# Two input loads in place of five at the start of a cross-attention and FFN kernel

**Profiler page.** How to read it: one execution, slowest core, us unless ns; L and a number is a source line. 1 busy time by engine, 2 the same in 40 slices (tenths; PEclk the granted TensorE clock), 3 DMA queues, 4 the chain that set the end, 5 groups by cost and what they waited for, 6 DMA issues and landing times.

```text
span 81.0 us, 1404 instructions; the slowest of 8 cores (79.1 to 81.0 us)
## 1 busy us (share of the span) xinstructions
PE 66.2 (82%) x423; PEld 48.6 (60%) x423; DVE 65.4 (81%) x189; ACT 43.9 (54%) x117; POOL 47.3 (58%) x67
## 2 busy tenths in 40 slices
PE   5980299998999979999449999999887397797780
PEld 2310299987777768887349465455535276666570
DVE  3799133069999996799999999989999999999800
ACT  6022053934157874932476759557876355678540
POOL 7932006930077899999833007549999997488000
PEclk9999999999999999999965569999999999999999
DMA  0979999000000000000000000000000000101102
GB/s 23 263 99 202 354 334 315 34 0 0 0 0 4 8 0 0 0 0 8 0 4 0 0 0 0 0 0 4 0 0 0 0 4 8 65 0 65 64 1 65
DMA packets 1879, 3.90 MB, mean 48 GB/s; under 512 B 208, under 2 KB 976, under 8 KB 1872
## 3 DMA queue, kind: packets, MB, share of 16 engines
q1 hardware_dynamic: 1872, 3.81, 16.8%
HBM read 3.29 MB, written 0.52 MB: 47 GB/s over the span
## 4 chain that ended last, share of the span: by engine, by line
PE 38%; DVE 36%; DMA 9%; issue 9%; ACT 3%; SPq 2%; DVEq 0%
DMA ctx_T<-ctxT 9%; PE ps L1101 6%; PE ps L982 5%; PE ps L946 4%; PE ps L1020 4%; DVE hsz L848 4%; PE ps L953 4%; DVE hs L870 4%; DVE hy L863 4%; DVE hmax L842 3%; DVE h L836 3%; DVE C L746 3%; PE ps L938 2%; PE ps L1057 2%; PE ps L1037 2%
## 5 line engine op out<-in xcount | busy, mean ns | idle before, releaser
L982 PE MATMUL ps<-qbd,kTm 128*128 128x256 f32 x32 | 10.2, 472 | 0.0
L1057 PE MATMUL ps<-wT,xqT 128*128 128x352 f32 x16 | 6.9, 517 | 2.2 <-DVE h L836 2.1
L414 POOL TENSOR_TENSOR hg<-hs,hw 128x352 bf16<-128x352 f32 x7 | 7.3, 1041 | 2.2 <-DVE hs L870 2.1
L400 POOL TENSOR_TENSOR xg<-xs,xw 128x256 bf16<-128x256 f32 x4 | 3.0, 758 | 9.1 <-DVE xs L828 9.1
L982 PEld LDWEIGHTS ps<-qbd,kTm 128*128 128x128 f32 x32 | 7.5, 247 | 1.3
L1020 PE MATMUL ps<-vbd,C 128*64 128x34 f32 x128 | 5.2, 235 | 2.7 <-DVE C L746 2.7
L1094 PE MATMUL ps<-wdT,hqT 128*128 128x128 f32 x48 | 6.5, 278 | 1.0 <-ACT hqT L580 1.0
L1020 PEld LDWEIGHTS ps<-vbd,C 128*64 128x64 f32 x128 | 4.6, 148 | 4.0 <-DVE C L746 3.4
L863 DVE TENSOR_TENSOR hy<-h,hinv 128x352 f32<-128x352 f32 (+2 forms) x9 | 6.9, 775 | 0.1
L567 ACT ACTIVATE hsq<-hy 128x352 bf16<-128x352 f32 (+2 forms) x9 | 4.2, 464 | 5.1 <-DVE hy L863 4.9
L946 PE MATMUL ps<-wkv,ctx_T 128*128 128x32 f32 x16 | 3.8, 392 | 3.7 <-DMA ctx_T<-ctxT 3.7
(11 more groups left out here) (132 smaller groups left out, 183.8 us busy)
## 6 DMA issues: line engine op xcount, KB each, us to landing
cb<-c SPq DMA_DIRECT2D x1, 904.0 KB, 10.6
wall<-wts SPq DMA_DIRECT2D x1, 576.0 KB, 11.6
x_all<-x SPq DMA_DIRECT2D x2, 256.0 KB, 3.2
ctx_T<-ctxT SPq DMA_DIRECT2D x2, 256.0 KB, 7.4
v_raw<-v SPq DMA_DIRECT2D x1, 512.0 KB, 8.3
out<-out_sb SPq DMA_DIRECT2D x3, 128.0 KB, 1.8
pk<-pack SPq DMA_DIRECT2D x1, 195.0 KB, 5.7
out<-out_sb SPq DMA_DIRECT2D x2, 64.0 KB, 1.6
```

Of the source, the lines that this page charges most:

```text
L414: g.tensor_tensor(hg[t % RING][:, cut], hs[t % RING][:, cut], hw[t % RING][:, cut], ALU.subtract).then_inc(s_hg, 1)
L982: mm = te.matmul(LG[t][:, b2 * 256:(b2 + 1) * 256], kTm[:, b].rearrange("p h s -> p (h s)"), qbd[:, b].rearrange("p a s -> p (a s)"), star ...
L1057: te.matmul(GG[t][:, 0:I], xqT[:, t, :], wT[:, 0, 0:I], start=True, stop=True)
```

**Starting point.**

| what | value |
|---|---|
| measured time, median of 3 runs | 81.54 us (81.42 to 82.06) |
| span of the profiled execution, slowest core (core 0) | 81.0 us |
| spans of the 8 cores | 79.1 to 81.0 us |
| PE / DVE / ACT / POOL busy | 82% / 81% / 54% / 58% |
| core 0: first half of the context lands / `gsb` starts / span | 9.48 / 18.15 / 81.0 us |
| core 3: the same three | 8.58 / 17.25 / 79.6 us |
| issue to landing, median: `x` 3.2, `pk` 5.7, `ctx_T` 7.4, `v_raw` 8.3, `cb` 10.6, `wall` 11.6 us | |
| queue of the loads and stores: 1872 packets, 3.81 MB; under 2 KB 976 packets | |

**Task.**

```python
# q = layernorm(x), k = v = ctx, per sequence: S=64, E=128, 8 heads of 16
igate_preact = qkv @ igate_kernel + igate_bias        # qkv = concat(q, k, v)
fgate_preact = qkv @ fgate_kernel + fgate_bias
log_fg = log_sigmoid(fgate_preact); cs = cumsum(log_fg)
log_D = where(tril, cs[s] - cs[t] + igate[t], -inf)
D = exp(log_D - max(log_D))
C = (q @ k.T / sqrt(16)) * D
h = C / (max(abs(sum(C)), exp(-max_log_D)) + eps) @ v  # then a layernorm in each head
x1 = x + h
# FFN with blockwise FP4 quantised inputs and weights, I = 352
out = x1 + fp4_linear(silu(fp4_linear(xn, w_gate)) * fp4_linear(xn, w_up), w_down)
```

**Modification.**

`x` is loaded by one DMA of 128 rows of 4,096 bytes. The host puts the transposed context and the packed constants side by side, and one DMA of 128 rows of 5,656 bytes brings both. Each of the two has one semaphore; whoever waited for a half or for `pk` waits for the whole. The order of the computation on every engine is the same.

```diff
-        ctx_T = sb("ctx_T", [P, TOK])
+        ctxpk_sb = sb("ctxpk_sb", [P, TOK + PACK])
+        ctx_T, pk = ctxpk_sb[:, 0:TOK], ctxpk_sb[:, TOK:TOK + PACK]
         v_raw = sb("v_raw", [P, BC * A4, DH])
-        pk = sb("pk", [P, PACK])
...
         @block.sync
-            sp.dma_start(x_all[:, 0:4, :], x[:, 0:4, :]).then_inc(s_x[0], 16)
-            sp.dma_start(x_all[:, 4:8, :], x[:, 4:8, :]).then_inc(s_x[1], 16)
-            sp.dma_start(pk[:], pack).then_inc(s_pack, 16)
-            sp.dma_start(ctx_T[:, 0:TOK // 2], ctxT[:, 0:TOK // 2]).then_inc(s_ctx[0], 16)
-            sp.dma_start(ctx_T[:, TOK // 2:TOK], ctxT[:, TOK // 2:TOK]).then_inc(s_ctx[1], 16)
+            sp.dma_start(x_all[:], x).then_inc(s_x, 16)
+            sp.dma_start(ctxpk_sb[:], ctxpk).then_inc(s_ctxpk, 16)
...
-            pool.wait_ge(s_pack, 16)
+            pool.wait_ge(s_ctxpk, 16)
             g.tensor_tensor(wkv[:], gk[:, 1, :], gk[:, 2, :], ALU.add).then_inc(s_gw, 1)
...
             def ln1_stats(r):
-                dve.wait_ge(s_x[r], 16)
+                dve.wait_ge(s_x, 16)
...
                 pe.wait_ge(s_gw, 1)
                 for t in tiles:
-                    pe.wait_ge(s_ctx[2 * t // T], 16)
                     te.matmul(GKV[:, t * G2:(t + 1) * G2], ctx_T[:, t * P:(t + 1) * P], wkv[:], start=True, stop=True
```

More of the change, by code:

```diff
@@ L63, with xattn_ffn @@
 WARM = 11
-def xattn_ffn(nc, x, ctxT, v2, pack, c16, wts, out):
+def xattn_ffn(nc, x, ctxpk, v2, c16, wts, out):
     with ExitStack() as ctx:
@@ L194, in xattn_ffn @@
         DN = [ps[4 if t % 2 else 5][:, 0:P] for t in range(T)]
-        s_x = [sem(f"x_loaded{i}") for i in range(2)]
-        s_pack, s_c16 = sem("pack_loaded"), sem("bf16_constants_loaded")
-        s_ctx = [sem(f"ctxT_loaded{i}") for i in range(2)]
+        s_x, s_ctxpk, s_c16 = sem("x_loaded"), sem("ctxT_and_pack_loaded"), sem("bf16_constants_loaded")
         s_v2, s_w = sem("v_loaded"), sem("weights_loaded")
@@ L451, in mask_k @@
             def mask_k(h2):
[L453 to L456, removed]
+                act.wait_ge(s_ctxpk, 16)
+                a.activation(kTm[:, :, h2, :], ctx_T.rearrange("p (b s) -> p b s", s=S), ACT.Copy,
                              scale=head_mask[:, h2:h2 + 1]).then_inc(s_km, 1)
@@ L954, in gates_q @@
                               ).then_inc(s_gp, 1)
-            pe.wait_ge(s_pack, 16)
+            pe.wait_ge(s_ctxpk, 16)
             gates_kv(range(0, 4))
@@ L1170 @@
     wts[:, 6 * E:6 * E + I] = np.asarray(L0_ffn_w_down)
-    shared = {"pack": np.ascontiguousarray(pack), "c16": constants16(), "wts": wts.reshape(P, WB, BLK)}
+    shared = {"c16": constants16(), "wts": wts.reshape(P, WB, BLK)}
     in_maps = []
@@ L1177 @@
             "x": np.ascontiguousarray(xc.reshape(T, P, E).transpose(1, 0, 2)),
-            "ctxT": np.ascontiguousarray(cc.reshape(TOK, E).T),
+            "ctxpk": np.ascontiguousarray(np.concatenate([cc.reshape(TOK, E).T, pack], axis=1)),
             "v2": np.ascontiguousarray(cc.reshape(BC, S, A4, H2, DH).transpose(3, 1, 0, 2, 4)).reshape(P, BC * A4, DH),
@@ L1184 @@
     args = [nc.dram_tensor(n, in_maps[0][n].shape, mybir.dt.from_np(in_maps[0][n].dtype), kind="ExternalInput").ap()
-            for n in ("x", "ctxT", "v2", "pack", "c16", "wts")]
+            for n in ("x", "ctxpk", "v2", "c16", "wts")]
     out = nc.dram_tensor("out", (P, T, E), F32, kind="ExternalOutput").ap()
```

**Effect.** The edit cost 0.64% of the run time.

| | kernel before | changed kernel |
|---|---|---|
| median | 82.06 us (20 runs, 81.33 to 82.95) | 82.32 us (20 runs, 81.93 to 83.01) |
| ratio to the kernel before | 1 | 1.0064, 95% interval 1.0041 to 1.0087 |
| span of the slowest core, profiled execution | 81.0 us (core 0) | 81.0 us (core 4) |
| slowest core / mean of the cores, averaged over runs | 80.01 / 79.30 and 80.26 / 79.43 us (20 and 17 runs, beside the experiments) | 80.59 / 79.56 us |
| queue of loads and stores | 1872 packets | 1440 packets |

By the ratio the change costs 0.64%, or 0.0064 x 82.06 = 0.53 us; the two medians alone lie 0.26 us apart. Ratios and core averages use fast runs only, which leaves out 9 of the 29 executions of the kernel before that stood beside the first four experiments, so a ratio here isn't the quotient of two medians.

The account below looks back on a forecast made before the run. The loads bound the start: 8.0 + 0.35 + 8.67 = 17.0 us for the gate sum, 1.1 us earlier, or some 0.4 us if v stays. It took 0.85 us, predicting 80.7 us, range 79.5 to 82.1.

Parts of the forecast that it names:

- The end hangs on the gate sum, and the gate sum on TensorE's start: Start of the kernel: context landing at 9.48 us, then TensorE's 8.67 us path to the gate sum at 18.15 us.
- Fewer, longer loads fill the hole in the queues between 4 and 7 us: Load queues: three fewer loads and completions, same bytes; about half of the low-rate stretch between 4 and 7 us goes.
- The joint load lands near 8.0 us on the slowest core, against 9.48 for the first half: Loads: context and constants together land near 8.0 us, giving a gate sum at 17.0 us, 1.1 us earlier.
- The addition comes into the path and costs 0.35 us: GpSimd adds the gate weights only after the landing: 0.25 us of work and a handover, about 0.35 us.
- A second path, through v, holds the gate sum back: Reduction of v, centring, copy: gate sum not before 17.77 us, or 16.8 if v lands about 1 us sooner.
- Normalising all of x at once costs nothing: Normalising x starts later, waiting for all of x, but its result has over 3 us of slack before the transposes.
- The slower side: landing at 10.1 us and 82.4 us: Joint load no faster in bytes, lands at 10.1 us; TensorE 0.9 us later, 82.4 us; slower by over 1%: 0.19.

Follow-up runs that it names:

- the first four experiments: Against the kernel before: x alone by one DMA, 0.9943; joint load alone, 1.0145; changed kernel without the addition ahead of TensorE, 1.0040; with joint load cut in two, 0.9975.
- all seven kernels: The kernel before, the changed kernel (1.0064), the first four experiments' kernels, and x alone by one DMA with TensorE waiting for both context halves (1.0046).

**Why the prediction was wrong.**

The main cause: the joint load makes TensorE's first products, which before needed the constants and the first half of the context, wait for the whole context. Two runs show it. With x loaded by one DMA and every other load as it was, the kernel took 81.36 us, a ratio of 0.9943 to the kernel before. With the same loads, but TensorE's first products waiting for both halves of the context, it took 82.31 us, a ratio of 1.0046: 0.0103 x 82 = 0.84 us for the wait alone, and the two intervals (0.9916 to 0.9970, 1.0012 to 1.0081) lie apart. The two ran on different chips, on which the kernel before took 81.97 and 82.09 us. That wait outweighs what the change gains.

The way from the kernel before to the changed one in four steps, as differences of ratios: x by one DMA -0.57%; TensorE's wait for both halves +1.03%; joining constants and context into one load, without the addition in the way, -0.06%; the addition behind the joint load +0.24%. They add up to +0.64% because each is the difference of two neighbouring kernels, so the sum proves nothing. Only the first two are clear of the noise: the intervals of the kernels beside the last two overlap.

Point by point:

- *The end hangs on the gate sum, and the gate sum on TensorE's start.* Right. On all 16 cores of the two profiles a core ends 62.3 to 62.9 us after its gate sum starts, and on the slowest core of both kernels the sum starts 8.54 us after TensorE (9.61 to 18.15 us, 10.05 to 18.59).
- *Fewer, longer loads fill the hole in the queues between 4 and 7 us.* Right in direction, wrong in which part does it. The whole context was used 1.25 us sooner in the mean. With x alone by one DMA and the other rows as they were, it was already 1.03 us sooner (9.74 to 8.71), and the kernel took 81.36 us, a gain of 0.0057 x 82 = 0.47 us. The joint load brought another 0.22 us in the profiles' mean (8.71 to 8.49) and none that the times resolve: 82.07 us with it and without the addition in the way (ratio 1.0040), 82.31 us with five other loads and the wait for both halves (1.0046).
- *The joint load lands near 8.0 us on the slowest core, against 9.48 for the first half.* This is the step that failed. It lands at 9.47 us there, in the mean of the cores near 8.4. The forecast took 2.1 us off the arrival of the whole context (10.1 us, where the second half had landed, to 8.0); the runs show 1.25 us in the mean of the cores and 0.77 on the latest (first use 10.40 to 9.63). The 9.48 us of before was the landing of a half; the joint load also carries the other half, which was used only at 10.20 us on that core. TensorE used to start 0.97 us ahead of the first use of the whole context, in the mean of the cores (8.77 and 9.74). A gain of 1.25 us on the whole, less those 0.97 us and less the addition, leaves nothing: TensorE starts 0.14 us later. The wait for the whole had no term of its own in the sum; it was named only as the way to a slower time. With the joint load cut in two, so that TensorE's first products wait for constants and first half alone, the kernel took 81.57 us, 0.89% less than the changed one.
- *The addition comes into the path and costs 0.35 us.* Right in the mechanism: TensorE starts 0.58 us after the landing on the slowest core and 0.46 to 0.56 on the others, against 0.14 before. With TensorE reading the weights straight from the load, past the addition, the kernel took 82.07 us, a ratio of 1.0040 in place of 1.0064: 0.24%, or 0.20 us, with intervals that overlap, so its price isn't shown.
- *A second path, through v, holds the gate sum back.* It exists, but didn't bind on the slowest core of either kernel, where the gate sum waited 0.38 us for TensorE to the last. The reduction of v starts at 10.90 us there, against 11.39, so v came 0.5 us sooner and not 1 us. It binds on cores whose context comes early: on core 3 of the changed kernel TensorE starts at 7.96 us, the two copies to q's spread form take 2.60 us and not 0.87 while GpSimd centres v until 15.81, and the gate sum starts at 16.57. So a core that gains on its context doesn't gain all of it in time. With the joint load cut in two this path bound on the slowest core as well: the two copies took 2.00 us, to 16.84, and the sum started at 16.87.
- *Normalising all of x at once costs nothing.* Right. It ends at 10.22 us on the slowest core, against 8.09 before, and the transposes start at 11.75. The slack of over 3 us has shrunk to 1.5, and to 0.15 on core 3.
- *The slower side: landing at 10.1 us and 82.4 us.* Its mechanism was the neighbour of what came: landing at 9.47 to 9.61 us on the two slowest cores, plus the addition. That 82.4 is so near the measured 82.32 us is partly luck: it was a loss of 0.9 us from 81.54, and the measured loss is 0.53 us by the ratio.
- *The median of before.* The range started from 81.54 us, the median of 3 runs; over 20 runs the same kernel has 82.06 us. On the old base the changed kernel would be 81.54 x 1.0064 = 82.06 us, at the upper edge of the range of 79.5 to 82.1. The direction would still be wrong.

The prediction took the hole for the price of loads that finish one after the other, and read its depth from one microsecond of one core (30 GB/s); between 4 and 7 us the mean of the 8 cores was 164 GB/s. The packets of the trace say otherwise: on core 0 of the kernel before, the constants' packets ran from 3.29 us on, while the second half of x ran until 4.19, and the context's first half from 4.43, while the constants ran until 7.02. The Trainium skill, page "DMA: Bandwidth & Descriptors", section "Anatomy of one DMA — SWDGE (gpsimd) path", says that the DMA engines don't wait on semaphores and only consume their queues. The trace of these loads, issued by SyncE, agrees as far as those overlaps go: on that core no load waited for the end of the one ahead. The same page, in "Why a DMA increments its semaphore by 16 and not by 1", says that only the full count of 16 means that all data has landed, and that an intermediate count doesn't tell which bytes have. No run here waits for less than 16. What they show is the price of one count for all bytes: the same bytes in two loads let TensorE start at 7.77 us in the mean, in one load at 8.91.

What stays open: the slowest core lies further from the mean in the kernels with the joint load (0.98 to 1.03 us, averaged over runs) than in the kernel before (0.71 to 0.83) or with x alone (0.50). But it is 0.94 us in the kernel before when all 29 of its executions beside the first experiments are counted, and 0.84 with the joint load cut in two. The slowest core rose by 0.33 to 0.58 us over the kernel before, the mean of the cores by 0.13 to 0.27, so part of the loss sits in the spread. That one load on which everything waits makes the cores spread was not shown.

**What to carry to other kernels.**

A load is worth what its first reader waits for. Before loads are joined, list for each reader which bytes it needs and when the last of them lands; a join is safe among bytes whose first readers are the same or have slack, as with the two halves of x here (a ratio of 0.9943 when joined alone), and costs where an early reader inherits the landing of bytes it doesn't need yet. Look also for small work between a load and the engine on the path (here an addition of 0.25 us), which was hidden while its input came first and is exposed when it comes with the rest: TensorE then started 0.46 to 0.58 us after the landing, not 0.14. And take the effect on the slowest core from several executions: the profile of before was an 81.0 us execution of a kernel whose slowest core usually takes 80.0 to 80.3.

**What the runs showed of the hardware.**

- **Longer rows were worth little.** The median time of one packet, over the traces of all seven kernels, and bytes per ns worked out from it:

```
row bytes   median ns   bytes per ns
1560        66          23.6
2048        84          24.4
3608        141         25.6
4096        159         25.8
5656        216         26.2
7232        274         26.4
```

At these medians x, constants and context together take (512 x 84 + 128 x 66) / 16 = 3.2 us on 16 engines before, and 128 x (159 + 216) / 16 = 3.0 us after. The context lands some 8 us after the first issue all the same. In between, packets are far slower than their median: the constants' packets take 174 ns in the mean in the kernel before, and between 4 and 7 us single ones take 1.0 to 2.7 us. So rows were the wrong place to look; what slows those packets wasn't shown.

- **x by one DMA sped up the loads behind it.** With x alone joined, the constants' packets, the same in size and number, took 81 ns in the mean of the 8 cores, against 174 before; they were through at 5.37 us in the mean, against 6.60. With x alone joined and the wait for both halves, the loads being the same, it was 84 ns. Why the second load of x slows what follows was not tried.
- **Two starts of the first load.** In the changed kernel the first packet of x comes at 1.7 us on cores 0, 3, 5 and 6 and at 2.3 us on 1, 2, 4 and 7, though SyncE issues it at 0.74 on all. The four late cores use the joint load 1.3 us later in the mean. Both starts are in the other kernels too (six and two cores in the profile of before, where the late ones were not the slowest), so this is no effect shown to be the change's.
- **The first eight gate products took 1.05 to 1.9 us, by core.** The timelines of core 3 and core 4 of the changed kernel:

```profile
7.96 1.05 PE L938 MATMUL ps<-wkv,ctxpk_sb 128*128 128x32 f32 x8 [2.10 <-POOL wkv L306]
...
10.05 1.89 PE L938 MATMUL ps<-wkv,ctxpk_sb 128*128 128x32 f32 x8 [4.40 <-POOL wkv L306]
```

On core 3 the granted clock was 1.00 (2.4 GHz) until 9 us; on core 4 it had fallen to 0.50 (1.2 GHz) before TensorE, idle since the warm-up products, started at 10.05 and took 1.89. An earlier landing can so pay twice: on core 5 of the changed kernel, whose group took 1.05 us, the gate sum started 7.39 us after TensorE and not 8.54. On core 3 it started 8.61 after, held by the path through v. It isn't the whole rule: core 0 of the kernel before took 1.89 us with a granted clock of 1.00 in the records.
